# Attention stage of a quantized macaron block: column tiles in pairs, residual by accumulating transfer, subtraction on GpSimd

### What does this kernel compute?

```python
def layer(x):
    x = x + 0.5 * ffn(layernorm(x))
    x = x + attn(layernorm(x))
    return x + 0.5 * ffn(layernorm(x))

def attn(x):                      # all products elementwise, cumsum along the sequence
    V = x
    K = jnp.exp(_linear(x, Wk1, bk1))
    K_cum = jnp.cumsum(K, axis=1) + 1e-06
    S = jnp.cumsum(K * V, axis=1) / K_cum
    Q = jax.nn.sigmoid(_linear(x, Wq1, bq1))
    O_ar = S * Q
    E = concat([zero, V[:, 1:, :] - O_ar[:, :-1, :]])
    K2 = _ma_k_activation(_linear(concat([zero, x[:, :-1, :]]), Wk2, bk2))   # a sigmoid
    S2 = jnp.cumsum(K2 * E, axis=1)
    Q2 = concat([zero, _ma_q_activation(Q)[:, :-1, :]])                      # linear in Q
    return _linear(O_ar + S2 * Q2, Wproj, bproj)

def ffn(x):                       # activations to 8 bits, weights to three values
    return bitlinear(silu(bitlinear(x, w_gate)) * bitlinear(x, w_up), w_down)
```

### What does the change do?

Column tiles are taken in pairs P: one VectorE or ScalarE operation covers two tiles where it can (the running sums, Exp of K and the two Tanh stay one to a tile), and the buffers are pairs as well, two deep instead of three. The four Tanh of a pair stand together, in its second step. The subtraction V - O_ar moves from VectorE to GpSimd. The output unit is copied from PSUM by ScalarE and added to x1 in HBM by an accumulating transfer issued by GpSimd, in place of a load of x1, a sum on VectorE and a store to x2. Output units start one step later, and the preparation of the second FFN stands at other places of the last chunk.

```diff
-    src_of = [x_hbm, x2_hbm]
+    src_of = [x_hbm, x1_hbm]
...
+    OUT = [at(f"out{i}", [128, D], F32, O_WD + 16 * KB + i * 4096) for i in range(2)]
+    OA = [at(f"oa{i}", [128, 2, AT + 1], F32, O_WD + 24 * KB + i * 4128) for i in range(2)]
+    KB_ = [at(f"kb{i}", [128, 2, AT], F32, O_H + 64 + i * 4096) for i in range(2)]
+    KV = [at(f"kv{i}", [128, 2, AT], F32, O_H + 64 + 8192 + i * 4096) for i in range(2)]
+    EB = [at(f"eb{i}", [128, 2, AT], F32, a) for i, a in enumerate((O_H + 18432 + 8224, O_AQ + 4096))]
+    VB = [at(f"vb{i}", [128, 2, AT], F32, O_H + 32 * KB + i * 4096) for i in range(6)]
+    TQ = [at(f"tqa{i}", [128, 2, AT + 1], F32, O_XR + i * 4128) for i in range(2)]
+    XNT = [at(f"xnt{i}", [128, 8, AT + 1], BF16, a) for i, a in enumerate((O_XR + 8256, O_H + 18432))]
+    K2 = [at(f"kk{i}", [128, 2, AT], F32, O_XR + 16480 + i * 4096) for i in range(2)]
...
-    def sync_out(c, u):
-        t4, hf = divmod(u, 2)
-        ti = 4 * c + t4
-        if hf == 0:
-            if ti >= 2:
-                Y.wait_ge(d_st[t4 % 2], ("x2", ti - 2))
-            else:
-                Y.wait_ge(t_down, (0, NC - 1, 1, NP - 1))
-                Y.wait_ge(d_keep[2], 0)
-            Y.then_inc(sy.dma_start(out=XR[t4 % 2][:, :], in_=x1_hbm.ap()[ti * 128:(ti + 1) * 128, :]),
-                       d_xo[t4 % 2], ("x1", ti))
-        else:
-            Y.wait_ge(*out_signal(c, u))
-            Y.then_inc(sy.dma_start(out=x2_hbm.ap()[ti * 128:(ti + 1) * 128, :], in_=XR[t4 % 2][:, :]),
-                       d_st[t4 % 2], ("x2", ti))
-
...
+        prep(1, 0, 11)
+        prep(1, 0, 12)
+        for c, u in last_units(units):
+            out_proj(c, u, 7)
+        prep(1, 0, 15)
...
+        def pair_kv(P):
+            r = P % 2
+            V.wait_ge(s_k, 2 * P + 1)
+            V.wait_ge(s_vb, 2 * P + 1)
+            if P >= 2:
+                V.wait_ge(v_mix, (P - 2, "oa"))
+                V.wait_ge(g_kvc, P - 2)
+            else:
+                V.wait_ge(t_down, (0, NC - 1, 1, NP - 1))
+            V.then_inc(ve.tensor_tensor(out=KV[r][:, :, :], in0=KB_[r][:, :, :], in1=VB[P % 6][:, :, :], op=ALU.mult),
+                       v_kv, P)
+
+        def pair_scan(P, h, tile, carry, gone, done):
+            c, dp = divmod(P, 4)
+            if c > 0:
+                V.wait_ge(gone, P - 4)
+            x = tile[P % 2][:, h, :]
+            V.then_inc(ve.tensor_tensor_scan(out=x, data0=x, data1=x, initial=carry[:, 2 * dp + h:2 * dp + h + 1],
+                                             op0=ALU.add, op1=ALU.bypass), done, (P, h))
+
+        def mix_s(P):
+            r = P % 2
+            V.wait_ge(s_rec, P)
+            V.wait_ge(v_scankv, (P, 1))
+            V.wait_ge(g_kvc, P)
+            V.then_inc(ve.tensor_tensor(out=KV[r][:, :, :], in0=KV[r][:, :, :], in1=KB_[r][:, :, :], op=ALU.mult),
+                       v_mix, (P, "s"))
+
+        def mix_o(P):
+            r = P % 2
+            V.wait_ge(v_mix, (P, "s"))
+            V.wait_ge(s_q, 2 * P + 1)
+            if P >= 2:
+                V.wait_ge(v_mix, (P - 2, "ob"))
+                V.wait_ge(g_oac, P - 2)
+            else:
+                V.wait_ge(t_down, (0, NC - 1, 1, NP - 1))
+                V.wait_ge(d_keep[2], 0)
+            V.then_inc(ve.scalar_tensor_tensor(out=OA[r][:, :, 1:AT + 1], in0=TQ[r][:, :, 1:AT + 1], scalar=1.0,
+                                               in1=KV[r][:, :, :], op0=ALU.add, op1=ALU.mult), v_mix, (P, "oa"))
+
+        def mix_k2(P):
+            r = P % 2
+            V.wait_ge(g_sub, P)
+            V.wait_ge(s_k2, 2 * P + 1)
+            V.then_inc(ve.scalar_tensor_tensor(out=K2[r][:, :, :], in0=K2[r][:, :, :], scalar=1.0, in1=EB[r][:, :, :],
+                                               op0=ALU.add, op1=ALU.mult), v_mix, (P, "k2"))
+
+        def mix_ob(P):
+            c, dp = divmod(P, 4)
+            r = P % 2
+            V.wait_ge(v_scan2, (P, 1))
+            V.wait_ge(g_s2c, P)
+            V.wait_ge(g_tq0, P)
+            V.then_inc(ve.scalar_tensor_tensor(out=K2[r][:, :, :], in0=TQ[r][:, :, 0:AT], scalar=1.0, in1=K2[r][:, :, :],
+                                               op0=ALU.add, op1=ALU.mult), v_mix, (P, "q2"))
+            V.wait_ge(v_mix, (P, "q2"))
+            if c >= 2:
+                V.wait_ge(t_out, (c - 2, 7))
+            V.then_inc(ve.scalar_tensor_tensor(out=OB[c % 2][:, 2 * dp:2 * dp + 2, :], in0=K2[r][:, :, :],
+                                               scalar=K2SCALE / 4.0, in1=OA[r][:, :, 1:AT + 1], op0=ALU.mult, op1=ALU.add),
+                       v_mix, (P, "ob"))
 
...
+        for P in range(NP2 + 1):
+            old, new = P > 0, P < NP2
+            if old:
+                mix_s(P - 1)
+            if new:
+                pair_kv(P)
+            if old:
+                mix_o(P - 1)
+            if new:
+                V.wait_ge(v_kv, P)
+                pair_scan(P, 0, KB_, kcc, g_kcc, v_scank)
+                pair_scan(P, 1, KB_, kcc, g_kcc, v_scank)
+                pair_scan(P, 0, KV, kvc, g_kvc, v_scankv)
+            if old:
+                mix_k2(P - 1)
+            if new:
+                pair_scan(P, 1, KV, kvc, g_kvc, v_scankv)
+            if old:
+                V.wait_ge(v_mix, (P - 1, "k2"))
+                pair_scan(P - 1, 0, K2, s2c, g_s2c, v_scan2)
+                pair_scan(P - 1, 1, K2, s2c, g_s2c, v_scan2)
+                mix_ob(P - 1)
+            for n in next_prep(P):
+                prep(1, 0, n)
         ffn(1)
...
+                    if f == 1 and c == 0 and 1 <= p <= 4:
+                        out_copy(NA - 1, 2 * p - 2, (7, 4, 5)[(2 * p - 2) % 3])
+                        out_copy(NA - 1, 2 * p - 1, (7, 4, 5)[(2 * p - 1) % 3])
...
+        def k_exp(s):
             c, dc = divmod(s, 8)
+            P, h = divmod(s, 2)
             S.wait_ge(t_proj, (c, dc, 0))
             S.wait_ge(v_small, "bias")
+            if P >= 2:
+                S.wait_ge(v_mix, (P - 2, "s"))
             else:
                 S.wait_ge(t_down, (0, NC - 1, 1, NP - 1))
+            S.then_inc(se.activation(out=KB_[P % 2][:, h, :], in_=bank(s % 2), func=AF.Exp, bias=bsb[:, 8 + dc:9 + dc]),
+                       s_k, s)
+
+        def q_k2(s):
+            c, dc = divmod(s, 8)
+            P, h = divmod(s, 2)
             S.wait_ge(t_proj, (c, dc, 1))
+            if P >= 2:
+                S.wait_ge(v_mix, (P - 2, "q2"))
+                S.wait_ge(g_tqc, P - 2)
             else:
                 for i in range(2):
                     S.wait_ge(d_st[i], (0, NC - 1, i))
+                S.wait_ge(v_small, ("ystat", NC - 1, 1, 1))
+            S.then_inc(se.activation(out=TQ[P % 2][:, h, 1:AT + 1], in_=bank(2 + s % 2), func=AF.Tanh, scale=0.5,
                                      bias=bsb[:, dc:dc + 1]), s_q, s)
             S.wait_ge(t_proj, (c, dc, 2))
+            if P >= 2:
+                S.wait_ge(v_mix, (P - 2, "ob"))
+            S.then_inc(se.activation(out=K2[P % 2][:, h, :], in_=bank(4 + s % 2), func=AF.Tanh, scale=0.5 * K2SCALE,
                                      bias=bsb[:, 16 + dc:17 + dc]), s_k2, s)
 
+        def recip(P):
+            x = KB_[P % 2][:, :, :]
+            S.wait_ge(v_scank, (P, 1))
+            S.wait_ge(g_kcc, P)
+            S.then_inc(se.activation(out=x, in_=x, func=AF.Ln, scale=2.0, bias=c_2eps), s_rec, (P, "ln"))
+            S.wait_ge(s_rec, (P, "ln"))
+            S.then_inc(se.activation(out=x, in_=x, func=AF.Exp, scale=-1.0), s_rec, P)
+
+        def out_copy(c, u, b):
+            t4, hf = divmod(u, 2)
+            ti = 4 * c + t4
+            S.wait_ge(t_out, (c, u))
+            if ti >= 2:
+                S.wait_ge(d_add[ti % 2], ti - 2)
+            else:
+                S.wait_ge(t_down, (0, NC - 1, 1, NP - 1))
+                S.wait_ge(d_keep[2], 0)
+            S.then_inc(se.copy(out=OUT[ti % 2][:, hf * 512:(hf + 1) * 512], in_=bank(b)), s_out, (c, u))
 
...
+        units = attn_units()
+        for P in range(NP2):
+            if P > 0:
+                recip(P - 1)
+            for s in (2 * P, 2 * P + 1):
+                c, dc = divmod(s, 8)
+                k_exp(s)
+                if s in units:
+                    out_copy(*units[s], 7)
+                if s % 2 == 1:
+                    q_k2(s - 1)
+                    q_k2(s)
+                if c + 1 < NA:
+                    if dc < 4:
+                        norm(c + 1, dc)
+                    else:
+                        turn(c + 1, 2 * (dc - 4))
+                        turn(c + 1, 2 * (dc - 4) + 1)
+            for n in next_prep(P):
+                prep(1, 0, n)
+        recip(NP2 - 1)
+        for c, u in last_units(units):
+            out_copy(c, u, 7)
+        for n in next_prep(NP2):
+            prep(1, 0, n)
...
+        def add_out(c, u):
+            t4, hf = divmod(u, 2)
+            ti = 4 * c + t4
+            if hf == 1:
+                G.wait_ge(s_out, (c, u))
```

(208 more changed lines are left out.)

121 lines of the change are left out of this document (4 added, 117 removed).

### What did one profiled run look like?

How to read it: one execution, slowest core, us unless ns; L and a number is a source line. 1 busy time by engine, 2 the same in 40 slices (tenths; PEclk the granted TensorE clock), 3 DMA queues, 4 the chain that set the end, 5 groups by cost and what they waited for, 6 DMA issues and landing times.

```text
span 3670.3 us, 60831 instructions; the slowest of 8 cores (3648.7 to 3670.3 us)
## 1 busy us (share of the span) xinstructions
PE 3285.3 (90%) x23558; PEld 2295.9 (63%) x23558; DVE 2453.8 (67%) x4605; ACT 1821.2 (50%) x2492; POOL 257.1 (7%) x466
## 2 busy tenths in 40 slices
PE   0076999999999999987888986999999999999998
PEld 0054777777777777753343433777777777777775
DVE  2166666666777777648999995666666666666664
ACT  3787344444434444437888873444444444444442
POOL 0000000000000000003444441000000000000000
PEclk9998999999999999998999997999999999999999
DMA  6674210110011100162222223311111111111100
GB/s 206 217 254 170 92 38 35 41 36 35 36 51 38 35 36 35 47 109 70 81 81 104 83 91 115 110 35 36 35 47 35 37 40 36 36 51 37 36 24 35
DMA packets 82188, 253.50 MB, mean 69 GB/s; under 512 B 9201, under 2 KB 13297, under 8 KB 81394
## 3 DMA queue, kind: packets, MB, share of 16 engines
q1 hardware_dynamic: 77746, 241.22, 19.1%
q0 software_dynamic: 4160, 8.39, 1.5%
HBM read 195.05 MB, written 62.91 MB: 70 GB/s over the span
## 4 chain that ended last, share of the span: by engine, by line
PE 76%; DVE 8%; ACT 6%; DMA 4%; issue 3%; SPq 2%; DVEq 0%; POOL 0%; ACTq 0%; POOLq 0%
PE ps L707 24%; PE ps L685 22%; PE ps L670 21%; PE ps L772 5%; PE ps L792 2%; SPq L396 1%; DMA stg<-wut 1%; PE ps L751 1%; PE ps L650 1%; ACT stg L1270 1%; DVE xr L1036 1%; DMA xrb<-x1s 1%; DMA stg<-wdt 1%; DVE kk L1167 1%; DVE hring L986 1%
## 5 line engine op out<-in xcount | busy, mean ns | idle before, releaser
L670 PE MATMUL ps<-aq,wg 128*128 128x256 bf16 x8192 | 989.1, 274 | 29.8 <-DVE pp L958 18.8
L685 PE MATMUL ps<-aq,wu 128*128 128x256 bf16 x8192 | 981.7, 273 | 21.7 <-DVE hring L986 17.4
L707 PE MATMUL ps<-wd,hring 128*128 128x512 fp8e4 x4096 | 955.1, 381 | 21.9 <-ACT hring L1337 10.7
L670 PEld LDWEIGHTS ps<-aq,wg 128*128 128x128 fp8e4 x8192 | 803.6, 98 | 197.0 <-issue 37.3
L685 PEld LDWEIGHTS ps<-aq,wu 128*128 128x128 fp8e4 x8192 | 801.7, 98 | 123.2 <-issue 28.9
L1333 ACT ACTIVATE pp<-pp 128x512 f32<-128x512 f32 x512 | 321.8, 628 | 899.5 <-DVE pp L958 896.4
L958 DVE TENSOR_TENSOR pp<-ps,cgb 128x512 f32<-128x512 f32 x512 | 351.9, 687 | 612.6 <-PE ps L670 610.0
L707 PEld LDWEIGHTS ps<-wd,hring 128*128 128x128 bf16 x4096 | 400.5, 98 | 426.3 <-issue 31.1
L986 DVE TENSOR_TENSOR hring<-ps,pp 128x512 f32<-128x512 f32 x512 | 351.8, 687 | 186.8 <-PE ps L685 134.9
L1341 ACT ACTIVATE pp<-hring 128x512 f32<-128x512 f32 x512 | 322.5, 630 | 297.1 <-DVE hring L986 297.1
L1337 ACT CAST hring<-tq 128x512 bf16<-128x512 int32 x512 | 311.5, 618 | 161.5 <-DVE tq L1027 161.5
(11 more groups left out here) (132 smaller groups left out, 2590.7 us busy)
## 6 DMA issues: line engine op xcount, KB each, us to landing
stg<-wut SPq DMA_DIRECT2D x20, 1024.0 KB, 10.8
xp<-x SPq DMA_DIRECT2D x32, 512.0 KB, 3.3
stg<-wgt SPq DMA_DIRECT2D x16, 1024.0 KB, 19.2
stg<-wdt SPq DMA_DIRECT2D x16, 1024.0 KB, 20.3
xr<-x SPq DMA_DIRECT2D x32, 512.0 KB, 3.8
x1s<-xr SPq DMA_DIRECT2D x32, 512.0 KB, 2.9
xt<-x1s SPq DMA_DIRECT2D x32, 512.0 KB, 6.2
xrb<-x1s SPq DMA_DIRECT2D x32, 512.0 KB, 3.9
```

What stands on the lines that cost most here:

```text
L670: mm = te.matmul(out=ps[:, k, t2 * CT:(t2 + 1) * CT], lhsT=WG[:, ic, i0:i0 + 128], rhs=aq[c % 2][:, ic, :], start=(ic == 0), stop=(ic == 7))
L685: mm = te.matmul(out=ps[:, 2 + k, t2 * CT:(t2 + 1) * CT], lhsT=WU[:, ic, i0:i0 + 128], rhs=aq[c % 2][:, ic, :], start=(ic == 0), stop=(ic ...
L707: mm = te.matmul(out=bank(4 + hf), lhsT=hq[sl][:, i2, t2 * 128:(t2 + 1) * 128], rhs=WD[:, 2 * pr + i2, hf * 512:(hf + 1) * 512], start=(pr ...
```

### What were the times without the change?

| | before |
|---|---|
| time, median of 3 | 3671.66 us (3667.12 to 3873.15) |
| the profiled execution | 3671.34 us, span 3670.3 us |
| cores, span | 3648.7 to 3670.3 us, granted clock 0.981 to 0.982 |
| busy | PE 3285.3 us (90%), DVE 2453.8 (67%), ACT 1821.2 (50%), POOL 257.1 (7%) |
| 1900 to 1950 us | PE 42.54 us busy, DVE 47.97, ACT 41.24, POOL 21.73 |
| 2000 to 2050 us | PE 45.85, DVE 47.83, ACT 42.34, POOL 21.99 |
| 2200 to 2250 us | PE 26.73, DVE 35.35, ACT 21.93, POOL 11.95 |
| chain that ended last | PE 76%, DVE 8%, ACT 6%, DMA 4%, issue 3% |

### What was expected?

Attention was taken as bound by two engines in turn: TensorE in the four steps that turn tiles, VectorE nearly full in the others. 49 - 6 - 19 - 4 = plus 20 us gave 3692 us, range 3635 to 3750.

### Faster or slower?

Change in run time: +3.1%.

| | before | after |
|---|---|---|
| time, median of 4 | 3670.66 us | 3784.34 us |
| ratio | 1 | 1.0312, 95% interval 1.0288 to 1.0335 |
| the profiled execution | 3671.34 us, span 3670.3 us | 3785.21 us, span 3784.1 us |
| granted TensorE clock, cores | 0.981 to 0.982 | 0.969 to 0.971 |
| busy, PE / DVE / ACT / POOL | 3285.3 / 2453.8 / 1821.2 / 257.1 us | 3319.8 / 2413.2 / 1758.0 / 320.2 us |

A forecast was written before the change was run, and what follows sets the result against it.

The forecast's parts named there:

- The wait for bank 6, plus 49 us: Second step of a pair, chunks 1 to 6: TensorE stands about 4.1 us more while ScalarE works, 12 times; plus 49 us.
- The later output units, put at nothing: Start of a chunk: the prediction's sum has no term for output units starting one step later.
- A gain of 6 us in the steps without turns: Four steps of a chunk that turn no tiles: VectorE loses two passes a tile; 0.5 us a pair, 12 pairs, minus 6 us.
- A gain of 19 us in the last chunk: Last attention chunk: VectorE's 14.44 us wait for a load of x1 goes, with smaller gaps like it; minus 19 us.
- A gain of 4 us in the first chunk: First attention chunk, which has no output units: smaller gaps of the load-wait kind go; minus 4 us.
- GpSimd's subtraction holds VectorE up: VectorE in attention: the subtraction moved to GpSimd was expected to delay VectorE in its turn, giving back part of its gain.
- a second way, to 3760 us: Every pair stretches if GpSimd's subtraction is several times slower or accumulating transfers delay copies; near 3760 us; over 2% slower: chance 0.12.

### Why was the prediction wrong: direction and first cause right, size less than a fifth?

The forecast was 3692 us (3635 to 3750), 20 us more than before, and the kernel took 3784.34 us, 114 us more. Two steps failed above all: the price of the wait for PSUM bank 6 was set too low, and the later output units were put at nothing. **The main cause is the order of ScalarE's list: with the four Tanh of a pair between the copy of the output unit and the copies that empty PSUM bank 6, TensorE stands 5.03 us before it can turn the second tile of a step, and then starts at half clock. With only these Tanh put ahead of the copy, the kernel took 3709.97 us, 74 us less.** The second cause is the date of the output units: with them one step later and nothing else it took 3751.55 us, 33 us less; with both edits 3679.83 us, 1.0011 of before (0.9973 to 1.0049). Together they take back 104.5 of the 114 us.

- **The wait for bank 6, plus 49 us.** The forecast had ScalarE empty the bank late in 12 pairs, behind the copy of the output unit, a table load and four Tanh. The mechanism was right and the wait nearly so: 3.8 us more a pair (5.03 for 1.26 us), where 4.1 was said. The term was mis-sized because it held the wait alone. Behind it the granted clock is 0.50, and eight matmuls take 3.57 and 2.55 us in place of 1.91: each such pair loses 5.8 us in its second step. The same order also makes TensorE wait 1.02 us for a Tanh in two steps of a chunk, which the prediction left out. With the Tanh ahead of the copy alone 74 us came back, not 49.
- **The later output units, put at nothing.** The first output unit of a chunk needs the last pair of the chunk before, and a pair ends later than a single tile. The change gives the units one step more, which was not enough: 4.26 us of waiting in each steady chunk and 8.60 us in the second, with slow matmuls behind (3.26 for 1.90 us). This term was missing from the sum; with the units one more step later and nothing else 33 us came back.
- **A gain of 6 us in the steps without turns, where VectorE was taken to be nearly full.** There was next to nothing to gain. These steps were taken as 8.2 us, from an average and from 9.71 us for every step with turns. Read from the starts of projections in the kernel before they are 7.38 to 7.57 us, TensorE's matmuls with no wait; of the four steps with turns two take 9.7 us, and the other two 10.9 and 11.1 us, which the average had put on the steps without.
- **A gain of 19 us in the last chunk.** It lost 6.2 us. VectorE's wait of 14.44 us for a load of x1 went, as said, but the sum took it as time of the kernel and did not ask what came in its place. TensorE had waited 7.1 us in this chunk for VectorE's residual sums; now it waits 13.6 us for copies of output units on ScalarE, 4.91 and 6.25 us of it where the copy stands behind a normalization and a reciprocal. How much of the last chunk this alone costs was not tried; in every edited kernel the last chunk stayed 1.1 to 5.7 us longer than before.
- **A gain of 4 us in the first chunk.** Right in direction and half of what was measured: 8.4 us (67.6 us for 76.0). No run tells where it comes from.
- **GpSimd's subtraction holds VectorE up.** Right as a mechanism: it takes 2.95 us and a running sum beside it 3.13 us in place of 1.27, and with nothing changed but the subtraction back on VectorE the sums take 1267 ns again. But that kernel took 3774.21 us in its profiled execution against 3785.21 (other executions 3781.18 and 3797.57): VectorE had time, being busy 64.3 of 92.1 us in a chunk. The forecast named a second way, to 3760 us, by slow GpSimd work or by accumulating transfers that hold the copies back. The first half was not what made the kernel slow. No run takes the transfers out, but the trace shows ScalarE's copies waiting for TensorE and not for them (163.2 of 168.1 us). GpSimd does matter in another way: with the two main causes mended, its late copy of a single column kept TensorE waiting 3.93 us a chunk, and with that copy made early as well the kernel took 3658.81 us (0.9958 of before, 0.9940 to 0.9976).

So the pairs, the moved subtraction and the accumulating transfer did no great harm in themselves, and in the steady chunks no good either: with three changes of order alone the same work runs 12 us faster than before, but a steady chunk takes 71.9 us against 71.1 and the last chunk 4.0 us more, while the first is 11.0 us shorter. What stays open is the last chunk, and what in the change shortens the first.

### What carries over to other kernels?

When operations are grouped on an engine that works through a list in order, ask for each item what now stands ahead of it and who waits for its result: fewer table loads gained nothing here, because the group stood between the end of TensorE's work and the copies that free its next bank. Price a wait of TensorE with what follows it: here 3.8 us more of waiting cost 5.8 us. Before counting a gain from a relieved engine, read one step's starts from the timeline rather than an average, and when a wait is removed, look for what takes its place.

### What did the hardware show that was not expected?

- The clock after a wait: after each of the twelve waits of 5.03 us the next eight matmuls took about 3.6 us, at a granted clock of 0.50. Shorter waits went either way, at the same length and in the same place. In the changed kernel with the Tanh ahead of the copy and the output units one step later the wait of 3.93 us was followed by 3.62 us for eight (granted 0.50) in three of five chunks and by 1.91 us (1.00) in two; in the kernel before the change the wait of about 2.4 us at the first turn of a chunk was followed by 3.05 to 3.16 us (0.57 to 0.58) in three of six chunks and by 1.91 us in three. So the length of the wait alone does not tell. With the subtraction back on VectorE in that kernel, the wait of 3.93 us became 2.84 us, 1.1 us less, and the steady chunk went from 75.0 to 71.6 us: it saved more than its own length.
- GpSimd's subtraction of 1024 columns took 2.95 us beside VectorE's running sum and 2.17 us at the very end, where VectorE stood still; VectorE's took 1.20 us. The Trainium skill ("GPSIMD Engine Reference", section "3.1 Elementwise — side-by-side cycle accounting") gives a ratio of 1.96 for a longer addition; 2.17 over 1.20 is 1.8, so the trace roughly agrees.
- A table load took 1283 ns in every kernel, and the Tanh behind it started 1.30 us after the load did, so a switch of tables cost 1.3 us here.
